# Another order of each engine's units in an eight-batch, two-layer network kernel, with the function-table changes of ScalarE counted and grouped

## The diff under test

All five strings of `ORDER` (TensorE, VectorE, ScalarE, GpSimd, and the DMA queue of SyncE) and the string `BANKS` are replaced by others. Each string holds the same units as before. Units, tiles, buffers, the number of streams and the choice of engine for every unit stay the same. In the ScalarE string (1,394 units before and after) neighbouring units that need a table differ in it 123 times before and 108 times after. Element 2 starts earlier relative to elements 0, 1 and 3, and the last units on TensorE belong to elements 7 and 4 in place of 6, 4 and 5.

```diff
 ORDER = {
     "PE": (
-        "10080010110200010300100200380130030110410530220030300420120220300510610700600730430510820510420900800930630710a20620710c"
+        "80010010110200010300100200380130020030120110430210520230320300400510610700600730420430510820510900800930620630710a20710c"
...
-        "65745f65865b65c65d65e65965a65f"),
+        "75d75e45b45c45975f45a45d45e45f"),
...
     "POOL": (
...
-        "60l60o"),
+        "40o70o"),
     "SP": (
...
-        "60m40n60n70n"),
+        "40m50n70n40n"),
 }
 BANKS = (
-    "010101020000102030222041451413435113111134135131142312312313453413031023450013502046206206206246246207426046464624052052"
...
+    "010101020001010112131240450403453003003034034501341401210341507150170700027027017351077057025724040520605206750274024626"
...
```

The units of a ScalarE list that need the silu table are numbers 0p to 0t, 0w and 12 to 14; those that need the gelu table are 3h to 3j and 4p to 4r. One piece of the ScalarE string, of elements 4 to 7 late in the kernel, as an example:

```diff
     "ACT": (
...
-        "64e64264d64864f74r64g74q64964a74p44n64b64h44o74s44q74t64i64j44r64k44p64l64m64n64o44s44t64q64r64p64s64t"),
+        "44i74h54l74b44k54m74j74i74k44l54n54o44m74l54q74m54p54r74n44n74o44o74q54s74p74r54t44q44p44r74s74t44s44t"),
```

More of the change, by code:

```diff
@@ L196 @@
     "PE": (
[L197 to L232, removed]
@@ L233 @@
-        "74c74b44q44r63s63r74d63t74j63u74p63v74q74r74x63w74e44x44d63x44k74k74l44l74m74y64264364064163y63z74s64474z75074n64544s646"
-        "64764g74t74u75144z45074v44p44e74w44m44t44u45164844y44n75375264964f44v45264a45375444w75545464h75664i64o75764b64c64j64d64p"
-        "64e75845564q45664r64x45764k64l64s64m64y64n75b75c75d64z75e65075975a64t64u45865164v75f64w45b45c65265345d65445e65545965645a"
-        "65745f65865b65c65d65e65965a65f"),
-    "DVE": (
[L238 to L249, removed]
-        "22050632i50722303y32j50803z32k50932l50a32m50c04050b50d50e04250f21z21x22204304132n22d50g50h50i04450j04532o04632p04750k50l"
-        "50m50o50n50q32t32q32u50p50r32r40050s40140250t50u50v50w32y40332v32z22e50x32w32s50y51050z51233333033432x51133151340422f405"
-        "40640733540840951433240a51540b40c51640d33640e40f22g51740g40h40i40j33740k22h51833840l40m40n40o51940q40p40r33922i51a22j40s"
-        "51b40t40u33c40v33b40w40x33a22k40y22l40z33d22m51c41051d33e22n51e41241141333f22o33g22p41441541633h51f33k51g51h33l33i41722t"
-        "22q22u51i41822r33p51j33q33m51k41933n33j41a51l33u22y41b51m33v22v22z33r41c22w33o41d22s33s51n51o23341e33w51p23451q33t22x33x"
-        "41f41g41h23041i23141j33y33z41k41l23541m51s51r51t51u23651w23251v52934041n41o34234334152741p41q34452834552b23752a346238525"
-        "34752652c51y23952452051z23c23b23a52352151x70023d52270152d23e70241s70341t41r41u23f23g70470552e23k23l70623h70752f70870970a"
-        "23i70b70c70d70e70f70g70h52g70i70j70k70l70m70n23p70o52h70q70p70r23m23q70s23j70t23n70u70w70v70x70y52i70z52j42941w52k41v710"
-        "52l71271171323u52m23r23v52n42a23s42871471523o42771623w42571752o42652p23x42b71842c23t41y42471971a52t71b52q52u71c42071d52r"
-        "41z71e42142341x52y52v52z42242d71f71g71h52w23y71i23z71j71k71l53353471m52s71n71o71p42e71q52x24042f24224324124424553024671s"
-        "71r42g71t53171w24772971u71v72860072a60160272772b60372572672c71y53272472071x72360472160571z60672260772d60860960a53560b60c"
-        "42h60d60e53660f60g60h60i60j60k42i60l60m72e60n42j53760o60q60p60r53842k42l60s72f60t60u42m60v60w60x60y42n60z72g539610612611"
-        "61353c42o42p53b61461572h53a61653d61753e42t42q42u61853f42r53g61972i61a72j42y61b42v72k42z61c72l61d42s53h61e42w72m43343453k"
-        "61f53l61g61h72n53i43061i43161j72o72p61k61l42x61m53p43553m53q43661n61o53n61p61q72t72q72u53u43253r72r53v53j53s72y72v72z61s"
-        "61r72w61t61u61w62962762862a62562662b61v62c61y62462362062161x61z62262d72s72x73373073453w43773153o43853x62e73262f53t62g439"
-        "73562h73662i43c43b43a62j62k62l43d62m53y43e73753z62n73843f43g62o62p73954043k43l73c62q62t73b62u62r43h73a54273d62v62y43i62z"
-        "62w73e62s54343p43q73f73g63363063462x54163173k54473l73h63543m63254573i63673p73q54663773m63843n73j73n73u43u73v63943v54763c"
-        "63b63a73r63d73o73s63e43r43s63f73w63g73t43j73x43w43o43x63k63l63h43t73y73z63i63p63q63m63j43y43z63n74063u63v63r63o63s743742"
-        "74163w74474563x63t44074644274744363y63z441444445640446447642643641644645646647"),
@@ L305 @@
-    "POOL": (
-        "80180010000030010110210410510310710610810a10910b10c20000100200400500310d10e00700600810g10f10h00a00b00910j10i10k10m10l10n"
-        "00c10o00d00e00g00f00h00j00i00k00m00l00n00o30130230430530330730830630a30b30930c30d20130e20230g30f30h20420520330j30k30i30m"
-        "50030n20720820630l20a20b30o20920c40020d20e20g20h20f20j20k20i20m20n20l50120o50250450350550750850650a70050b50950c401402404"
-        "40540350d50e40740840640a40b50g50f50h40970170260050j40c50k50i70470570350m50l50n70770870670a70970b50o70c40d40e60160240g40h"
-        "60460360540f60760660840j40k70d70e60a60b60970g70h70f60c70j70k40i70i70m70n40m40n70l40l60d70o60e40o60g60h60f60j60k60i60m60n"
-        "60l60o"),
@@ L312 @@
-    "SP": (
-        "10000080480180680780880080280580380980a20080b101001300102103002003104301105004201005302303106202203107006007304305108204"
-        "20510900800930630720620730830920820910a10b10c00b00a00c10d10e00d00e10f10g30a30b30c10h10i00f00g20b10j10k00h20a20c10l00i10m"
-        "30d30e00j00k10n50000l50150200m50350450530f30g20d50600n20e40050750850930h40140230i40340440540640740840930j30k20f20g30l20h"
-        "30m50a20i50b50c40a40b40c30n70050d50e20j70170220k70370470570620l70770870920m50f50g50h40d40e50i70a70b70c60020n60160260370d"
-        "70e60460560660760860940f40g50j40h50k70f70g40i60a60b50l60c50m70h70i60d60e60f60g40j40k60h70j70k60i70l70m50n60j60k40l40m60l"
-        "60m40n60n70n"),
+        "80010010110200010300100200380130020030120110430210520230320300400510610700600730420430510820510900800930620630710a20710c"
@@ new lines @@
+        "10b10f10e10d00a00c10g00b30800f00e00d20810h00g10i10j30900h00i20900j10k30a10l10n10p10m10o10q30c30b10r20a30f30e30d20c30g20b"
+        "20f10s00k10t10u10w20e10v30h00l00n00p30i00m00o00q30j00r20d20g10y10x00s10z11000t00u11100v11211b11g00w30k30l30n11e30p11c30m"
+        "11d30o11i30q11f30r11h11711811911411511a11311620h20i00y00x00z11j20j01101001201b01g11k11l11n01e11m11o11q11s30s11p11w11r11v"
+        "11t30t01d01c11u11x11y11z30v12112312012712212612401f30u01i12512912812a12c30w12b12d12e12h12i20k12f01h01712g12k12j12l12n12p"
@@ new lines @@
+        "20l12m12o01901420n01801a12q01301501620p12r20m20o12s30y01j12t30x30z31120q31031220r01l01k01n12u31b01m01o12v01p01q01s12w01r"
+        "01t01w01v13501u01y31e01x01z02102312x02012y13402202402602720s02502902802a02c20t02b02d02e02h02i20v02f12z13613713d02j02l02g"
+        "02k20u02n02m13013102o02p13802q13213e13302r13f31g02s20w13g13m13a13913h02t13b13n31c31d13c13o13j13i13p31i31f13k13q13l31h02u"
+        "31731431831931302w13s13r02v13t03513u31531a31613v20y13w02x20x02y13x03402z14214314014113y13z20z21121003621203014403103703d"
@@ new lines @@
+        "14503803214614714g03303e21b03f03g03m14821g21e31j03903a03h14903b14f03c03n14a31k03o31l03j03i03p31n03q14h14c14b14i14o14j14d"
+        "14p14e03k03s03r31m31o03l14q03t31p14l14k14r14x14s14m14y14n03u31q03v31s31w03w14z31r31t31v14u14t15031u03x15114v31x14w042043"
+        "03y03z04004115315231y04415404531z32115504615604704g15732032232315832632432721d04832515b15c15915a15d15e04904f15f04a328329"
+        "32a32c32b04h32d04i04o32e32h04c04b32f04j04d04p04e04q32i32g04r04x32k04k04l04s04m04y04n32j04z32l50005032n32m04t04u05132o04v"
@@ new lines @@
+        "32p50150221c04w32q21i21f05305232r21h21705421832s05521421932t05621521305721a21650305821j05b05c05905a05d05e32u21k21l21n21m"
+        "21o21q32w21p21r21s21w33550405f21t21v32v21x21z22150521u21y50622322022222722432x22632y33422822a22c22522950722b22d22e22h22i"
+        "22f32z33622g22j22k33722l50822m33033122n22p40033222o22q40133d22r33840233333e50950a22s40322t33f33g33m33a33933h50c33b33n50b"
+        "33c33o22u33j33i50f33p22v33q50e22w23550d33k33l22x33s33r40450g22y23422z33t40533u50h33v50i33w23650j23023123723d23840623223e"
@@ new lines @@
+        "23333x23f34234333y33z23a23934034123g23m40734423h34540834634740934g23b23n23o23c50k23p50l23j23i50n50p23q34850m50o34934f50q"
+        "40a23k50r34a23l23s23r40c40b34h34i23t34o23u34c34b23v40f23w34j40e40d34d34p23x34q34r34x40g24224324024123y23z34k34l50s34e34m"
+        "50t34s24434z35050v24550u34n40h34y24634t34u40i35140j24724g34v24850w24924f34w35335224a35435550y35624h50x24i35724o24c24b24j"
+        "40k35824d40l40n40p24p40m35b35c24k24l35935a35d35e24q24r24x35f24s24e40o40q50z24m24z24y25051051140r24t24u25124n51224v51b51e"
@@ new lines @@
+        "51g24w51c51d25325251f25470051i25570170225640s70340t25740u40v40w51h51725851825b25c25925a25d25e51451970425f51551a705513516"
+        "70640y40x40z51j41041141241b70760041g60170860251k51l60351n41e51m51o51q70951p51r51s51w51v51t41c51u51y70a51x51z604520521523"
+        "52252452752670c70b52860570f70e70d52a60652552952c70g52b60752d52e52h52f52i41d60870h52j52l70i52n52g52k70j60952m52o52p41f41i"
+        "52q41h52r60a52s52t60b60c60f60e60d41741441841941a41541341660g52u70k41j70l70n70p70m70o70q60h41l52w60i41k53560j41m41n41o41q"
@@ new lines @@
```

(121 more changed lines are left out.)

34 lines of the change are left out of this document (removed).

## The computation

```python
# layer 0, mixer: state-space scan, then gated attention in chunks of 256
x_dbl = u @ xproj_w.T;  dt, Bm, Cm = split(x_dbl)
dt = softplus(dt @ dt_w.T + dt_b);  A = -exp(A_log)
h = exp(dt_t[..., None] * A) * h + (dt_t * u_t)[..., None] * B_t   # 16 states
y = einsum('bdn,bn->bd', h, C_t) + u * D_p
# silu of projections, softmax attention, silu of the output
# layer 0, feed-forward: down(silu(gate(x)) * up(x)), integer weights
# layer 1, attention: 16 heads of 8, causal softmax
attn = softmax(where(causal, scores, -inf)); out = (attn @ V) @ Wo.T + bo
# layer 1, feed-forward slot: 2 x (local attention, 8 heads, window 64; gelu-gated MLP)
x = x + local_attention(l2norm(q), l2norm(k), v) @ wo
h = a * gelu(g, approximate=False);  x = x + h @ w2 + b2
```

## The kernel as it stood

| | before |
|---|---|
| time, median of 3 runs | 1740.66 us (1738.55 to 1747.6) |
| the profiled execution | 1741.72 us, span 1739.9 us |
| mean granted TensorE clock | 0.924 |
| instructions in the trace | 32,913 |
| moved by DMA | 121.75 MB, mean 70 GB/s |
| vector unit on GpSimd | 367.3 us busy, 21% |

### Profiler output for the unedited kernel

One profiled execution on the slowest core, in us unless ns is written; L12 is line 12 of the kernel. 1 busy time (PEld: TensorE's weight loads), 2 busy tenths in 40 slices (PEclk: granted clock), 3 DMA queues, 4 the chain that ended last, 5 costly groups with the idle time before them and its releaser, 6 DMA issues.

```text
span 1739.9 us, 32913 instructions
## 1 busy us (share of the span) xinstructions
PE 1434.9 (82%) x13044; PEld 849.7 (49%) x13044; DVE 1254.2 (72%) x2201; ACT 1268.0 (73%) x2878; POOL 367.3 (21%) x222
## 2 busy tenths in 40 slices
PE   3667697889888998888889887789798898988986
PEld 1122454345556554445456534555345564656664
DVE  6999978565886549968786878764977685477554
ACT  5523792779668787787798484878588985898875
POOL 2000000003144130410252021221003451045440
PEclk8776996899999999899999998989899998999998
DMA  7774224013023012323003433003320140000100
GB/s 250 232 242 138 73 76 98 3 26 74 11 52 60 23 39 84 117 81 121 19 19 81 92 105 103 16 9 88 106 98 17 24 94 10 10 17 20 31 20 19
DMA packets 70985, 121.75 MB, mean 70 GB/s; under 512 B 6864, under 2 KB 28112, under 8 KB 69072
## 3 DMA queue, kind: packets, MB, share of 16 engines
q1 hardware_dynamic: 70832, 119.65, 24.5%
...
## 4 chain that ended last, share of the span: by engine, by line
PE 36%; ACT 28%; DVE 28%; issue 5%; DMA 1%; POOL 0%; SPq 0%; ACTq 0%; DVEq 0%; POOLq 0%
ACT tiles L1591 8%; ACT L1425 5%; PE psum L602 5%; DVE neg_max L1197 5%; DVE tiles L1119 5%; PE psum L848 4%; DVE tiles L1113 2%; DVE tiles L1123 2%; PE psum L880 2%; ACT tiles L1535 2%; ACT tiles L1632 2%; PE psum L881 2%; PE psum L833 2%; PE psum L980 2%; PE psum L947 2%
## 5 line engine op out<-in xcount | busy, mean ns | idle before, releaser
L1754 POOL TENSOR_TENSOR tiles<-tiles 128x1024 f32<-128x1024 f32 x64 | 155.1, 2424 | 669.7 <-DVE tiles L1376 669.7
L602 PE MATMUL psum<-cst,tiles 128*128 128x128 f32 x1408 | 211.4, 287 | 87.9 <-DVE tiles L1337 32.6
L602 PEld LDWEIGHTS psum<-cst,tiles 128*128 128x128 f32 x1408 | 163.3, 146 | 164.9 <-issue 102.5
L1591 ACT ACTIVATE tiles<-psum,lmax,invn 128x128 f32<-128x128 f32 x512 | 226.3, 470 | 15.2 <-DVE lmax L1247 11.8
L1197 DVE TENSOR_REDUCE neg_max<-psum 128x2 f32<-128x1024 f32 (+3 forms) x176 | 189.8, 1117 | 32.5 <-PE psum L800 32.3
L673 PE MATMUL psum<-tiles,cst 128*128 128x512 f32 x256 | 152.4, 728 | 43.1 <-DVE tiles L1123 43.1
L1765 POOL TENSOR_TENSOR tiles<-tiles,lsum 128x1024 f32<-128x1024 f32 x64 | 126.9, 1983 | 280.7 <-DVE lsum L1251 280.7
L1425 ACT ACT_TABLE_LOAD x124 | 159.1, 1283 | 2.9 <-PEq L1968 0.7
L1119 DVE TENSOR_TENSOR_SCAN tiles<-tiles 128x512 f32<-128x512 f32 x128 | 157.2, 1259 | 2.7 <-ACT tiles L1484 0.5
L1484 ACT ACTIVATE tiles<-tiles,colp 128x512 f32<-128x512 f32 x128 | 90.3, 719 | 87.3 <-DVE tiles L1119 79.1
L1232 DVE TENSOR_REDUCE ssq<-tiles 128x16 f32<-128x1024 f32 x64 | 77.8, 1215 | 86.3 <-ACT tiles L1680 86.0
...
## 6 DMA issues: line engine op xcount, KB each, us to landing
tiles<-bc_scratch SPq DMA_DIRECT2D x128, 512.0 KB, 4.8
...
```

Of the source, the lines that this page charges most:

```text
L602: ins = nc.tensor.transpose(ps[:, j * 128:(j + 1) * 128], src[:, j * 128:(j + 1) * 128], ident)
L1591: ins = fn(pr[:, i * 128:(i + 1) * 128], ps[:, i * 128:(i + 1) * 128], ACT.Exp, bias=own(lmax)[:, b, i:i + 1], scale=own(invn)[:, j, 0, 2 ...
L1754: tt(T(TURNED, 2), T(TURNED, 2), T(TURNED + 2, 2), ALU.add).then_inc(sem("qk_sum"), 1)
```

## Forecast, written ahead of the run

No engine was taken to bound the kernel alone; how well batches' dependent steps hide behind one another counts. 1740.7 less 10.5 (table loads) and 3 (rearrangement) gave 1727 us, range 1698 to 1760.

## Measured

Run time went down by 1.7%.

| | before | after |
|---|---|---|
| time, median | 1743.43 us (4 runs) | 1714.15 us (4 runs, 1709.68 to 1718.83) |
| ratio, 95% interval | | 0.9832 (0.9806 to 0.9858) |
| profiled execution, span | 1741.72 us, 1739.9 us | 1718.83 us, 1716.8 us |
| table loads in the trace | 124 | 108 |
| granted TensorE clock | 0.924 | 0.931 |

A forecast was written before the change was run, and what follows sets the result against it.

The forecast's parts named there:

- The number of loads: ScalarE's table loads: fifteen fewer at 1283 ns take 19.2 us off ScalarE, 10.5 us of it reaching the end.
- The share on the chain as a price: Table loads on the chain that ended last: 5% of it, 87 us of their 159, so 0.55 of time saved counts.
- The arrangement, 3 us: Rearranged units filling ScalarE and TensorE idle time, with the third batch brought forward between 87 and 500 us: 3 us gained.
- The strongest way to the other side: TensorE and VectorE stall behind ScalarE's strict order; TensorE's 305 us idle grows 30 us, giving 1760 us; slower 0.27.
- The fear for the clock: TensorE's clock could soften where its work becomes patchier: 0.87 between 87 and 500 us, 0.97 in the denser last stretches.

## Looking back

### Why the direction was right and the size half of what was measured

The main cause: the new order puts ScalarE's table loads where they hold up far less of the kernel. With every silu, tanh and gelu replaced by relu in the loaded table, so that 121 of the old order's 124 loads and 105 of the new order's 108 were gone, the old one went from 1745 to 1680 us and the new one from 1712 to 1701 us; the same replacement with the loads kept left both where they were. The loads cost the old order 64 us (error 5), 0.53 us each, and the new one 11 us (error 6), 0.10 us each, though each holds ScalarE for 1.283 us in both. Against these 52 us (error 8) stands that without loads the new order is 21 us (error 7) slower than the old one; about 31 us are left, the 29 of the measurement. ScalarE did not find more idle time right behind its loads: it waits there more than 0.1 us in 17 of 124 cases in the old order (some 40 us in all) and in 11 of 108 in the new one (some 19 us). What differs is that fewer loads stand on the chain that ended last, 23 in place of 73.

- *The number of loads.* The forecast was 15 loads fewer, at 55% of 1.283 us (the share of the loads' time that stood on the chain), 10.5 us. The traces have 16 fewer, as the new ScalarE string changes table 107 times and not 108; that count is a small slip. The step that failed is the use of one average share for the loads that go, and nothing for those that stay. Taking 16 loads, those around eight lone units, out of the old order gave 5 us (ratio 0.9969; 1739.5 against 1743.7 us, error 4), adding 16 to the new one, around eight copies spread over the kernel, cost 16 us (1730.6 against 1714.2 us, error 6). With 108 loads each the orders are 25 us apart, with 124 each 13 us: equal numbers did not bring them together from either side.
- *The share on the chain as a price.* 5% of the chain, 87 us, was read as what the old order's loads cost. Line by line it is 92.6 us, and taking 121 of the 124 loads away gave 64 us. In the kernel after 28.7 us of loads stand on the chain, and taking 105 of 108 away gave 11 us. So the chain overstates, perhaps because another chain takes over when the first one shortens (no run shows which), but it ranks the two orders rightly, and the difference of the two readings, 64 us, is near the 52 us measured.
- *The arrangement, 3 us.* This term was called the least certain and was the mis-sized one: with 5 to 8.5 us for the sixteen loads that are gone, some 20 to 24 of the 29 us are the arrangement's. It was looked for in idle time: ScalarE's waits for VectorE's scan went from 79.1 to 74.5 us, for the squares' products from 40.6 to 28.3 us, TensorE's for the scan from 43.1 to 46.6 us; TensorE's work between 87 and 500 us rose by 4.0 us, from 330.7 to 334.7 us. None of these holds the gain. In the same stretch VectorE's rose by 14.5 us, from 317.1 to 331.6 us, which the forecast did not look at; without loads both orders have VectorE at 336 to 337 us there, so this too is what the loads hold back. The gain was in the loads that both orders keep, which the forecast took to cost the same before and after. Of the 52 us between what loads cost the two orders, the sixteen that are gone make 8.5 at the old order's mean price of 0.53 us; some 44 us are the lower price of the rest, and from it go the 21 us by which the new order without loads is the slower one.
- *The strongest way to the other side.* TensorE's idle time was to grow by a tenth if ready units had to wait for their table. It fell, from 305 to 284 us. The new order does pay a price, 21 us when there are no loads, but that number does not say how much of it is due to holding ScalarE for units of one table and how much to the other stagger of the elements (when each one starts and ends relative to the others). The fear for the clock did not come true either: 0.924 before, 0.931 after, and 0.87 and 0.88 between 87 and 500 us.

The Trainium skill, page "ScalarE: Activation LUTs", section "What ACT_TABLE_LOAD costs", gives about 1283 ns for a load and about 1380 ns more for a drain, 2.66 us for a switch. The load agrees with all loads here. The drain shows in hardly any of them: at 224.52 us in the old order a load begins 0.02 us behind the unit before it, and the next unit starts 1.30 us later, and 107 of the 124 loads are followed as closely. Behind 16 of the others ScalarE's idle time ends when the next unit's input arrives, and behind one, at 1624.2 us, 1.75 us of it stay unexplained. By the page's sum 16 loads would be 42.6 us of ScalarE, an estimate from that page; in the traces they are 20.5 us of it (159.1 us for 124 loads, 138.6 for 108).

What stays open: the old order was not given the new stagger of elements alone, nor its own stagger with grouped table units, nor the new PSUM banks, so which of these makes the loads cheap has not been separated. The stagger differs more at the ends than at the starts: in the ScalarE string element 2 ends at unit 813 in place of 933 of 1,394, and element 6, which takes its tiles, starts at 817 in place of 939. That the loads cost less in the new order, and what that is worth, is shown; why each of them costs less is read from the chain alone.
